# A residual that joins the expert sum on TensorE: x1 divided by the gate, fewer warm products, one bias product moved

## Chip, cores and metric

One Trainium2 chip, all 8 cores, each with its own 128 rows of the sequence. The metric is the device time of the slowest core in microseconds.

## What is computed

An adaptive-norm transformer block: grouped attention, then a layer of 8 experts of which 2 count for each row. Cut to what matters here:

```python
x = x + ga * attention(layernorm(x) * (1 + ca) + sa)          # this is x1 below
h = layernorm(x) * (1 + cb) + sb                              # h2
logits = h @ router_weight.T + router_bias
scores = softmax over the two largest logits, 0 elsewhere
gate, up = split(h @ gate_up_proj[e] + gate_up_proj_bias[e])   # for each expert e
act = (clip(up, -7, 7) + 1) * min(gate, 7) * sigmoid(1.702 * min(gate, 7))
x = x + gb * sum_e scores[:, e] * (act @ down_proj[e] + down_proj_bias[e])
```

The gates are held away from zero: `gb = sign(gb) * max(|gb|, 0.25)`. So x1 / gb exists, and `x1 + gb * s` equals `gb * (x1 / gb + s)`.

## The kernel before

All engines run programs of their own, written out by hand, and meet only in semaphores. Each core computes keys and values of all 1024 rows, and queries, attention and experts for its own 128 (8 key tiles of 128 rows, 4 groups of 4 heads, D = 256 in two halves of 128).

**Attention.** Per group, TensorE makes scores, ScalarE their exponentials, TensorE the sum with the values (`values`), ScalarE copies that out (L483, `attention_out`), TensorE adds the parts (`head_rows`, L981), and VectorE normalises (`normalise_heads`, L678 a reciprocal of 4 columns, L680 a multiplication). For two groups together TensorE transposes (`attention_rows`, L988), VectorE copies the columns out (L686) and TensorE multiplies with the gated output weights (`project_out`, L1001). Bank 0 then holds x1, residual included. Between its heads' normalisations VectorE also casts the expert weights of experts 4 to 7 to their high parts (`gu_high_part`, L691, in the batches HIGH_AT_DVE), from which GpSimd makes the low parts (`gu_low_part`, L368). GpSimd makes the gates themselves much earlier (last step L384).

**Second norm.** VectorE takes the statistics of bank 0 (L564 to L571), GpSimd the inverse deviation (L326), ScalarE copies x1 to SBUF (L511), VectorE makes x1n (L575, called from L740). TensorE transposes x1n (L1073), half to bank 7 and half to bank 2; ScalarE and VectorE scale and shift a half each into h2T (L517, L743), then make its high and low part for the experts (L520, L746, L749). TensorE makes the logits (L1081), VectorE ranks them.

**Warm products.** `keep_warm(bank, n)` (L832) issues n products of 128x128 whose result nobody reads. In the trace every float32 product is two pieces, so n warm products are 2n pieces. Around the second norm there are 4, 1, 5 and 5 of them.

**Experts.** `gate_up_bias(e)` (L1065) starts expert e's bank with its bias, `gate_up(e)` (L1096, L1097, L1101) adds six products of 512 columns. The biases of experts 0 to 4 are issued ahead of the norm's transposes, that of expert 5 behind the logits, those of 6 and 7 in their own `gate_up`. After `gate_up(3)` the scores are transposed (L1129) into bank 0, columns 256 to 383, and ScalarE copies them to SBUF (L553). For each expert ScalarE makes the tanh and the scaled up half (L527, L532), VectorE the activation (L792, L800, L804), TensorE its transpose (`activation_rows`, L1110, bank 7), ScalarE the copy (L539) and TensorE the down products (L1119) that add up in bank 0. They are started by the product of the transposed scores with the down biases (L1137, start flag).

**The end.** VectorE multiplies bank 0 with the gate (L816), then adds x1 (L819), and the result is stored (L307).

Of the kernel before, what the change touches and what calls it, by code (L numbers as in the profile page):

```python
# [10 lines left out]
ALU = mybir.AluOpType  # L11
# [5 lines left out]
P = 128  # L17
T = 1024
D = 256
# [7 lines left out]
EXPERTS, INNER = 8, 256  # L27
# [41 lines left out]
GU_AHEAD = 6  # L69
# [8 lines left out]
def adaln_block(nc, first, x, wmod_a, wmod_b, wqkv, rows, wout, rwt, bgu, bdown, wgu, wdown, out):  # L78

    with ExitStack() as ctx:  # L80
        def sb(name, shape, dt=F32):
            return ctx.enter_context(nc.sbuf_tensor(name, shape, dt))
# [7 lines left out]
        ident = first_sb[:, C:C + P]  # L90
# [13 lines left out]
        b_down = sb("b_down", [EXPERTS, D])  # L104
# [16 lines left out]
        def w_down(e):  # L121
# [13 lines left out]
        w_mod_a = sb("w_mod_a", [P, C, 2 * D])  # L135
        gate_sign, gate_mag = (w_mod_a[:, i, :].rearrange("p (b d) -> p b d", b=2) for i in range(2))
        gates = sb("gates", [P, 2, D])


        stats = sb("stats", [P, KT + 1, 6])  # L140
# [32 lines left out]
        score = sb("score", [P, EXPERTS])  # L173
# [3 lines left out]
        scoreT = sb("scoreT", [EXPERTS, P])  # L177
# [10 lines left out]
        x_biased, out_bias, x1 = (x_sb[:, t, :] for t in (1, 2, 3))  # L188
        x1n = gates_raw[:, 0, :]
        h2T = attn_raw[:, 0, 0:D].rearrange("p (c t) -> p c t", c=C)  # L190
        out_sb = attn_raw[:, 0, D:2 * D]
# [5 lines left out]
        ps = ctx.enter_context(nc.psum_tensor("ps", [P, 8, BLK], F32))  # L197
# [14 lines left out]
        gates_full, gates_evac, gate_step, gates_ready, wout_gated, x_biased_ready = map(  # L212
            sem, ("gates_full", "gates_evac", "gate_step", "gates_ready", "wout_gated", "x_biased_ready"))
# [12 lines left out]
        proj_full, x1_ready = map(sem, ("proj_full", "x1_ready"))  # L226

        h2_act, h2_dve, logit_full, router_step, top_ready, equal_ready, top_exp, score_ready, scoreT_full, scoreT_ready = map(
            sem, ("h2_act", "h2_dve", "logit_full", "router_step", "top_ready", "equal_ready", "top_exp", "score_ready",
                  "scoreT_full", "scoreT_ready"))  # L230
# [1 line left out]
        gu_hi, gu_hi_dve, gu_lo, h2_hi_act, h2_hi_dve, h2_lo = map(sem, ("gu_hi", "gu_hi_dve", "gu_lo", "h2_hi_act", "h2_hi_dve", "h2_lo"))  # L232
        gu_full, tanh_ready, up_scaled, glu_ready, up_ready, act_ready, aT_full, aT_ready = map(
            sem, ("gu_full", "tanh_ready", "up_scaled", "glu_ready", "up_ready", "act_ready", "aT_full", "aT_ready"))
        down_done, out_gated, out_ready, bounds_ready = map(sem, ("down_done", "out_gated", "out_ready", "bounds_ready"))


        MISC = [("shift", 0, 0)]
# [162 lines left out]
        def _(act):  # L401
# [148 lines left out]
            tanh_of(3)  # L550
            scaled_up(3)
            act.wait_ge(scoreT_full, 1)
            nc.scalar.copy(scoreT[:, :], ps[0:EXPERTS, 0, 2 * P:3 * P]).then_inc(scoreT_ready, 1)  # L553
            for e in range(EXPERTS):
                activation_out(e)
                if e + EXPERT_BUFS < EXPERTS:
# [4 lines left out]
        def _(dve):  # L561
# [12 lines left out]
            def normalise(t, of, to):  # L574
                nc.vector.tensor_scalar(to, of, mean_var[:, t, 0:1], rstd[:, t:t + 1],  # L575
                                        ALU.subtract, ALU.mult).then_inc(xn_dve, 1)
# [95 lines left out]
            def normalise_heads(u):  # L672

                dve.wait_ge(misc_full, misc_count(("norm", u)))
                if u:
                    dve.wait_ge(misc_free, misc_count(("norm", u - 1)))
                heads = ps[:, 7, 0:HPG * VW].rearrange("p (h w) -> p h w", w=VW)
                nc.vector.reciprocal(rden[:, :], heads[:, :, HD]).then_inc(norm_step, 1)  # L678
                dve.wait_ge(norm_step, u + 1)
                nc.vector.tensor_tensor(attn[:, u, :, :], heads[:, :, 0:HD],  # L680
                                        rden[:, :].rearrange("p (h a) -> p h a", a=1).to_broadcast([P, HPG, HD]),
                                        ALU.mult).then_inc(misc_free, 1)

            def attention_columns(c):
                dve.wait_ge(misc_full, misc_count(("attnT", c)))
                nc.vector.tensor_copy(attnT[:, c, :], ps[:, 7, 0:P]).then_inc(misc_free, 1)  # L686

            def gu_high_part(i):
                e, c = divmod(i, C)
                dve.wait_ge(gu_in[e // 2], 16)  # L690
                nc.vector.tensor_copy(gu_high[:, e, c, :], w_gu[e // 2][:, e % 2, c, :]).then_inc(gu_hi_dve, 1)  # L691
# [30 lines left out]
                    normalise_heads(0)  # L722
            for i in HIGH_AT_DVE[0]:
                gu_high_part(i)
            for u in range(1, G - 1):
                normalise_heads(u)
                if u == G - 2:
                    attention_columns(0)
                for i in HIGH_AT_DVE[u]:
                    gu_high_part(i)  # L730
# [7 lines left out]
            dve.wait_ge(rstd_ready, PAIRS + 1)  # L738
            dve.wait_ge(x1_ready, 1)
            normalise(KT, x1[:, :], x1n[:, :])  # L740
            dve.wait_ge(mod_b_ready, 1)
            dve.wait_ge(xT_full, HALVES + 1)
            nc.vector.tensor_scalar(h2T[:, 1, :], ps[:, 2, 0:P], scale_b[:, 1:2], shift_b[:, 1:2], ALU.mult,  # L743
# [69 lines left out]

            dve.wait_ge(down_done, EXPERTS)
            dve.wait_ge(gates_ready, 1)
            nc.vector.tensor_tensor(out_sb, ps[:, 0, 0:D], gates[:, 1, :], ALU.mult).then_inc(out_gated, 1)  # L816
            dve.wait_ge(out_gated, 1)
            dve.wait_ge(x1_ready, 1)
            nc.vector.tensor_tensor(out_sb, out_sb, x1, ALU.add).then_inc(out_ready, 1)  # L819

        @block.tensor
        def _(pe):
# [6 lines left out]
            def keep_warm(bank, times):  # L829

                for _ in range(times):
                    nc.tensor.matmul(ps[:, bank, 0:P], warm[:, :], warm[:, :], start=True, stop=True)  # L832
# [213 lines left out]
            pe.wait_ge(max_done, HALVES * H)  # L1046
            project_out(0)
            head_rows(G - 1)
            keep_warm(2, 4)
            attention_rows(1)  # L1050
            keep_warm(2, 1)
            project_out(1).then_inc(proj_full, 1)
# [1 line left out]
            def gate_up_bias(e):  # L1054

                bank = GU_BANKS[e % len(GU_BANKS)]
                if e == 0:
                    pe.wait_ge(bgu_ready, 2)
                    pe.wait_ge(pick_ready, 1)
                    pe.wait_ge(exp_done, score_step(G, 0, 0))  # L1060
                    pe.wait_ge(attn_evac, G)
                if e >= len(GU_BANKS):
                    pe.wait_ge(glu_ready, e - len(GU_BANKS) + 1)
                    pe.wait_ge(up_scaled, e - len(GU_BANKS) + 1)
                nc.tensor.matmul(ps[:, bank, :], pick[:, e, :], b_gu[:, :], start=True, stop=False)  # L1065


            for e in range(GU_AHEAD - 1):
                gate_up_bias(e)
            keep_warm(2, 5)  # L1070
            pe.wait_ge(xn_dve, PAIRS + 1)
            for c in range(C):
                last = nc.tensor.transpose(ps[:, (7, 2)[c], 0:P], x1n[:, c * P:(c + 1) * P], ident)  # L1073
            last.then_inc(xT_full, 1)
            pe.wait_ge(x1_ready, 1)
            keep_warm(0, 5)
            pe.wait_ge(h2_act, 1)
            pe.wait_ge(h2_dve, 1)
            pe.wait_ge(rwt_in, 16)
            for c in range(C):  # L1080
                last = nc.tensor.matmul(ps[:, 7, 2 * P:2 * P + EXPERTS], h2T[:, c, :], rw_t[:, c, :], start=(c == 0),  # L1081
                                        stop=(c == C - 1))
            last.then_inc(logit_full, 1)
            gate_up_bias(GU_AHEAD - 1)

            def gate_up(e):
                bank = GU_BANKS[e % len(GU_BANKS)]
                if e >= GU_AHEAD:
                    gate_up_bias(e)

                pe.wait_ge(gu_lo, (e + 1) * C)
                if e == 0:
                    pe.wait_ge(h2_hi_act, 1)
                    pe.wait_ge(h2_hi_dve, 1)
                for c in range(C):
                    nc.tensor.matmul(ps[:, bank, :], h2_high[:, c, :], gu_high[:, e, c, :], start=False, stop=False)  # L1096
                    nc.tensor.matmul(ps[:, bank, :], h2_high[:, c, :], gu_low[e][:, c, :], start=False, stop=False)  # L1097
                if e == 0:
                    pe.wait_ge(h2_lo, 1)
                for c in range(C):  # L1100
                    last = nc.tensor.matmul(ps[:, bank, :], h2_low[:, c, :], gu_high[:, e, c, :], start=False, stop=(c == C - 1))  # L1101
                last.then_inc(gu_full, 1)

            def activation_rows(e):
                pe.wait_ge(act_ready, e + 1)

                if e:
                    pe.wait_ge(aT_ready, e)
                for c in range(IC):
                    last = nc.tensor.transpose(ps[:, 7, c * P:(c + 1) * P],  # L1110
                                               act_sb[:, e % EXPERT_BUFS, c * P:(c + 1) * P], ident)
                last.then_inc(aT_full, 1)
# [10 lines left out]
            for e in range(GU_AHEAD):  # L1123
                gate_up(e)
                if e == EXPERT_BUFS - 1:

                    pe.wait_ge(x1_ready, 1)
                    pe.wait_ge(score_ready, 1)
                    nc.tensor.transpose(ps[0:EXPERTS, 0, 2 * P:3 * P], score[:, :], ident).then_inc(scoreT_full, 1)  # L1129
            for e in range(EXPERTS):  # L1130
                activation_rows(e)
                if e + GU_AHEAD < EXPERTS:
                    gate_up(e + GU_AHEAD)
                if e == 0:
                    pe.wait_ge(bdown_in, 16)
                    pe.wait_ge(scoreT_ready, 1)
                    nc.tensor.matmul(ps[:, 0, 0:D], scoreT[:, :], b_down[:, :], start=True, stop=False)  # L1137
                if e:
                    down(e - 1)
            down(EXPERTS - 1)  # L1140
# [54 lines left out]
```

## Time and profile before

| | us |
|---|---|
| median of 3 runs (lowest, highest) | 95.8 (95.67, 96.03) |
| the profiled execution | 95.71 |
| span of its slowest core (core 3) | 93.9 |
| its TensorE matmul busy | 86.4, 537 instructions |
| its VectorE, ScalarE, GpSimd busy | 58.5, 48.0, 42.8 |

The span runs from the first to the last instruction of a core; some 1.8 us of the execution's time lie around it. Ends of matmuls are modelled and overlap, so the start of one piece to the start of the next tells more than its length. The chain of work that ended last is followed back from the last instruction to what released it, and its pieces are merged by line.

### The profile page before, as it was taken

What the parts mean: (1) busy time and instruction counts of PE and PEld (TensorE: products, weight loads), DVE (VectorE), ACT (ScalarE), POOL (GpSimd) and SP (SyncE); (2) the same over time, 40 slices, a digit from 0 to 9 for tenths busy, and PEclk for the clock granted to TensorE, in tenths of its full rate; (3) what the DMA queues carried; (4) which work ended last, traced back from release to release, by engine and by line L of the source; (5) the groups of instructions that cost most, each with busy time, mean ns of one, the idle gap of its engine ahead of it and who ended that gap; (6) DMA issues with size and microseconds to landing.
All of it is one profiled execution on the core that took longest, in us unless ns stands there. A gap on an engine that the chain in (4) does not pass through costs nothing.

```text
span 93.9 us, 1639 instructions; the slowest of 8 cores (92.5 to 93.9 us)
## 1 busy us (share of the span) xinstructions
PE 86.4 (92%) x537; PEld 67.1 (71%) x537; DVE 58.5 (62%) x167; ACT 48.0 (51%) x108; POOL 42.8 (46%) x46
## 2 busy tenths in 40 slices
PE   5999499999989999999999999999999999999960
PEld 5999498979968986446745437267998787788840
DVE  0560787597898899799768370843485793347120
ACT  5000223584686899897559778420232634436310
POOL 7931321200099979999998898393200000000000
PEclk9999999999999999999999999999999999999997
DMA  2699998988999202992000000000000000000001
GB/s 52 116 80 232 372 204 255 383 331 328 349 311 293 105 3 59 415 311 108 0 7 0 0 0 0 0 3 7 0 0 0 0 0 0 0 3 0 0 0 56
DMA packets 2648, 10.29 MB, mean 110 GB/s; under 512 B 440, under 2 KB 704, under 8 KB 1744
## 3 DMA queue, kind: packets, MB, share of 16 engines
q1 hardware_dynamic: 2640, 10.19, 35.4%
q8 instruction: 4, 0.07, 0.3%
q14 instruction: 4, 0.03, 0.1%
HBM read 10.06 MB, written 0.13 MB: 109 GB/s over the span
## 4 chain that ended last, share of the span: by engine, by line
PE 69%; DMA 9%; ACT 9%; DVE 7%; issue 2%; SPq 1%; DVEq 0%
DMA w_mod_a<-in_wmod_a 9%; PE ps L973 8%; PE ps L959 8%; PE ps L1119 7%; PE ps L832 5%; PE ps L927 4%; PE ps L870 4%; PE ps L981 4%; PE ps L1096 4%; PE ps L1101 4%; PE ps L1097 4%; DVE neg_half L669 4%; ACT probs L475 4%; PE ps L826 3%; PE ps L1065 2%
## 5 line engine op out<-in xcount | busy, mean ns | idle before, releaser
L669 DVE TENSOR_REDUCE neg_half<-ps 128x1 f32<-128x512 f32 x32 | 20.4, 684 | 2.9 <-PE ps L927 2.7
L475 ACT ACTIVATE probs<-ps 128x512 f32<-128x512 f32 (+1 forms) x40 | 18.7, 526 | 4.5 <-PE ps L959 4.5
L832 PE MATMUL ps<-warm 128*128 128x128 f32 x108 | 15.6, 299 | 1.0 <-DVE warm L599 1.0
L832 PEld LDWEIGHTS ps<-warm 128*128 128x128 f32 x108 | 14.4, 211 | 1.1 <-DVE warm L599 1.0
L959 PE MATMUL ps<-queries,keys 128*128 128x512 f32 (+1 forms) x40 | 14.1, 411 | 0.4 <-ACT probs L475 0.4
L959 PEld LDWEIGHTS ps<-queries,keys 128*128 128x128 f32 x40 | 7.1, 188 | 7.6 <-ACT probs L475 4.2
L368 POOL TENSOR_TENSOR queries<-early,gu_high 128x512 fp32r<-128x512 f32 x8 | 10.8, 1374 | 2.7 <-DVE gu_high L691 2.7
L927 PE MATMUL ps<-keys,queries 128*128 128x512 f32 x32 | 11.5, 422 | 0.0
L326 POOL TENSOR_TENSOR rstd<-var_eps,minus_half 128x2 f32<-128x2 f32 (+1 forms) x5 | 3.7, 735 | 10.8 <-DVE var_eps L571 10.8
L973 PE MATMUL ps<-probs,v_op 128*32 128x512 f32 x64 | 8.3, 603 | 0.0
L411 ACT ACTIVATE early<-x_sb,minus_mean,rstd 128x256 f32<-128x256 f32 x4 | 2.4, 600 | 9.1 <-DVE minus_mean L588 9.1
L539 ACT COPY probs<-ps 128x256 f32<-128x256 f32 x8 | 3.0, 372 | 7.8 <-PE ps L1110 7.7
L792 DVE SCALAR_TENSOR_TENSOR probs<-probs,ps 128x256 f32<-128x256 f32 x8 | 3.3, 417 | 5.4 <-ACT probs L532 5.4
L1096 PE MATMUL ps<-gu_high,keys 128*128 128x512 f32 x16 | 6.4, 400 | 0.0
L927 PEld LDWEIGHTS ps<-keys,queries 128*128 128x128 f32 x32 | 5.8, 188 | 0.8 <-issue 0.2
L691 DVE CAST gu_high<-early 128x512 fp32r<-128x512 f32 x8 | 5.6, 747 | 0.0
L368 POOL TENSOR_TENSOR gu_low_own<-gu_first,gu_high 128x512 fp32r<-128x512 f32 x4 | 5.1, 1283 | 0.7 <-ACT gu_high L489 0.6
L981 PEld LDWEIGHTS ps<-first_sb,attn_raw 128*128 128x128 f32 x32 | 3.9, 191 | 1.6 <-ACT queries L466 0.9
L1101 PE MATMUL ps<-gu_high,keys 128*128 128x512 f32 x16 | 5.0, 394 | 0.0
L564 DVE BATCH_NORM_STATS2 stats<-x_sb 128x6 f32<-128x256 f32 x8 | 3.0, 416 | 3.2 <-DMA x_sb<-in_x 3.2
L336 POOL TENSOR_SCALAR b_gu_raw<-b_gu_raw 40x256 f32<-40x256 f32 x1 | 0.9, 854 | 8.8 <-PE ps L927 8.8
L527 ACT ACTIVATE probs<-ps 128x256 f32<-128x256 f32 x8 | 3.1, 388 | 3.0 <-PE ps L1101 3.0
(141 smaller groups left out, 168.2 us busy)
## 6 DMA issues: line engine op xcount, KB each, us to landing
early<-in_wgu SPq DMA_DIRECT2D x3, 1024.0 KB, 6.8
x_sb<-in_x SPq DMA_DIRECT2D x4, 256.0 KB, 8.3
w_mod_b<-in_wmod_b SPq DMA_DIRECT2D x1, 1024.0 KB, 10.4
gu_first<-in_wgu SPq DMA_DIRECT2D x1, 1024.0 KB, 12.6
w_mod_b<-in_wdown SPq DMA_DIRECT2D x1, 1024.0 KB, 6.4
gu_first<-in_wdown SPq DMA_DIRECT2D x1, 1024.0 KB, 7.8
w_mod_a<-in_wmod_a SPq DMA_DIRECT2D x1, 512.0 KB, 8.6
w_qkv<-in_wqkv SPq DMA_DIRECT2D x1, 384.0 KB, 8.6
```

Source lines behind the costliest of these rows:

```text
L368: nc.gpsimd.tensor_tensor(gu_low[e][:, c, :], w_gu[e // 2][:, e % 2, c, :], gu_high[:, e, c, :].bitcast(F32), ALU.subtract).then_inc(gu_lo, 1)
L475: nc.scalar.activation(probs[:, quad % PROB_BUFS, kt % 4, cols], ps[:, MAX_BANKS + n % SCORE_BANKS, cols], ACT.Exp, scale=1.0 / HD).then_i ...
L669: nc.vector.tensor_reduce(neg_half[:, n, half:half + 1], ps[:, at % MAX_BANKS, :], AXIS_X, ALU.max, negate=True).then_inc(max_done, 1)
L691: nc.vector.tensor_copy(gu_high[:, e, c, :], w_gu[e // 2][:, e % 2, c, :]).then_inc(gu_hi_dve, 1)
L832: nc.tensor.matmul(ps[:, bank, 0:P], warm[:, :], warm[:, :], start=True, stop=True)
L927: nc.tensor.matmul(ps[:, at % MAX_BANKS, :], q_max[:, g, i, :], k_op[:, g // 2, half * BLK:(half + 1) * BLK], start=True, stop=True).then_ ...
L959: nc.tensor.matmul(ps[:, MAX_BANKS + n % SCORE_BANKS, cols], k_op[:, u // 2, kt * P:(kt + 1) * P], q_exp[:, u, heads, :].rearrange("p i t ...
L973: last = nc.tensor.matmul(ps[j * VW:(j + 1) * VW, 6, :], v_op[:, 4 * part + j, u, :], probs[:, quad % PROB_BUFS, j, :], start=(part == 0), ...
L981: last = nc.tensor.matmul(ps[:, 7, i * VW:i * VW + SUMS], attn_raw[:, u % 2, i * P:(i + 1) * P], add_parts, start=True, stop=True)
L1096: nc.tensor.matmul(ps[:, bank, :], h2_high[:, c, :], gu_high[:, e, c, :], start=False, stop=False)
L1101: last = nc.tensor.matmul(ps[:, bank, :], h2_low[:, c, :], gu_high[:, e, c, :], start=False, stop=(c == C - 1))
L1119: last = nc.tensor.matmul(ps[:, 0, 0:D], actT[:, e % 2, c, :], w_down(e)[:, c, :], start=False, stop=(e == EXPERTS - 1 and c == IC - 1))
```

## The change

x1 is divided by the second gate and becomes the first term of the sum in bank 0, so that one multiplication with the gate gives the output. VectorE gets a reciprocal of the gate (in attention, behind its first batch of casts) and a multiplication with x1 (in the second norm, behind x1n and ahead of its half of h2T). TensorE gets one product of the identity with the quotient, with the start flag, ahead of the logits. VectorE's last addition goes. Warm products: 4 become 2, 5 become 4, 5 become 1. The bias of expert 5 moves from behind the logits into `gate_up(5)`. Since bank 0 is now in use, the transposed scores go to bank 7, and the first transposes of the experts wait until they are copied.

```diff
+        inverse_gate = sb("inverse_gate", [P, D])
+        x1_by_gate = sb("x1_by_gate", [P, D])
...
-            nc.scalar.copy(scoreT[:, :], ps[0:EXPERTS, 0, 2 * P:3 * P]).then_inc(scoreT_ready, 1)
+            nc.scalar.copy(scoreT[:, :], ps[0:EXPERTS, 7, 2 * P:3 * P]).then_inc(scoreT_ready, 1)
...
             for i in HIGH_AT_DVE[0]:
                 gu_high_part(i)
+            dve.wait_ge(gates_ready, 1)
+            nc.vector.reciprocal(inverse_gate[:, :], gates[:, 1, :]).then_inc(inverse_ready, 1)
             for u in range(1, G - 1):
                 normalise_heads(u)
...
             normalise(KT, x1[:, :], x1n[:, :])
+            dve.wait_ge(inverse_ready, 1)
+            nc.vector.tensor_tensor(x1_by_gate[:, :], x1[:, :], inverse_gate[:, :], ALU.mult).then_inc(x1_by_ready, 1)
...
-            nc.vector.tensor_tensor(out_sb, ps[:, 0, 0:D], gates[:, 1, :], ALU.mult).then_inc(out_gated, 1)
-            dve.wait_ge(out_gated, 1)
-            dve.wait_ge(x1_ready, 1)
-            nc.vector.tensor_tensor(out_sb, out_sb, x1, ALU.add).then_inc(out_ready, 1)
+            nc.vector.tensor_tensor(out_sb, ps[:, 0, 0:D], gates[:, 1, :], ALU.mult).then_inc(out_ready, 1)
...
             head_rows(G - 1)
-            keep_warm(2, 4)
+            keep_warm(2, 2)
             attention_rows(1)
...
-            keep_warm(2, 5)
+            keep_warm(2, 4)
             pe.wait_ge(xn_dve, PAIRS + 1)
...
             pe.wait_ge(x1_ready, 1)
-            keep_warm(0, 5)
+            keep_warm(0, 1)
+            pe.wait_ge(x1_by_ready, 1)
+            nc.tensor.matmul(ps[:, 0, 0:D], ident, x1_by_gate[:, :], start=True, stop=False)
             pe.wait_ge(h2_act, 1)
...
-            gate_up_bias(GU_AHEAD - 1)
 
             def gate_up(e):
                 bank = GU_BANKS[e % len(GU_BANKS)]
-                if e >= GU_AHEAD:
+                if e >= GU_AHEAD - 1:
                     gate_up_bias(e)
...
-                if e:
+                if e == 0:
+                    pe.wait_ge(scoreT_ready, 1)
+                else:
                     pe.wait_ge(aT_ready, e)
...
-                    nc.tensor.transpose(ps[0:EXPERTS, 0, 2 * P:3 * P], score[:, :], ident).then_inc(scoreT_full, 1)
+                    nc.tensor.transpose(ps[0:EXPERTS, 7, 2 * P:3 * P], score[:, :], ident).then_inc(scoreT_full, 1)
...
-                    pe.wait_ge(scoreT_ready, 1)
-                    nc.tensor.matmul(ps[:, 0, 0:D], scoreT[:, :], b_down[:, :], start=True, stop=False)
+                    nc.tensor.matmul(ps[:, 0, 0:D], scoreT[:, :], b_down[:, :], start=False, stop=False)
```

## Rows read from the trace of the kernel before

**Rows 1.** The page's first line: span of the slowest core and of all.
```profile
span 93.9 us, 1639 instructions; the slowest of 8 cores (92.5 to 93.9 us)
```

**Rows 2.** Chain that ended last, core 3, second norm: start us, us, what.
```profile
63.19 0.99 PE ps L832 x8
...
66.52 1.11 PE ps L832 x10
...
67.85 1.12 PE ps L832 x10
...
69.31 0.34 PE ps L1065
69.65 0.23 PE ps L1096
```

**Rows 3.** Timeline, core 3, normalisation to column copy, both times: start, us, engine, line.
```profile
58.89 0.23 DVE L680 TENSOR_TENSOR attn<-ps,rden 128x64 f32<-128x64 f32 x1
...
59.17 0.14 PEld L988 LDWEIGHTS ps<-first_sb,attn 128*128 128x128 f32 x1 [0.41 <-DVE attn L680]
...
59.54 0.29 DVE L686 COPY attnT<-ps 128x128 f32<-128x128 f32 x1 [0.42 <-PE ps L988]
...
63.44 0.22 DVE L680 TENSOR_TENSOR attn<-ps,rden 128x64 f32<-128x64 f32 x1
...
64.32 0.29 DVE L686 COPY attnT<-ps 128x128 f32<-128x128 f32 x1 [0.65 <-PE ps L988]
```

**Rows 4.** Timeline, core 3, from x1n to the logits' weights.
```profile
66.93 0.41 DVE L575 TENSOR_SCALAR gates_raw<-x_sb,mean_var,rstd 128x256 f32<-128x256 f32 x1 [0.69 <-POOL rstd L326]
...
67.96 0.41 DVE L743 TENSOR_SCALAR attn_raw<-ps,scale_b,shift_b 128x128 f32<-128x128 f32 x1 [0.62 <-PE ps L1073]
67.97 0.46 ACT L517 ACTIVATE attn_raw<-ps,shift_b,scale_b 128x128 f32<-128x128 f32 x1 [1.67 <-PE ps L1073]
...
68.69 0.53 PEld L1081 LDWEIGHTS ps<-rw_t,attn_raw 128*128 128x128 f32 x4
```

**Rows 5.** Timeline, core 3, VectorE and GpSimd from the gates on; idle before in brackets.
```profile
41.43 1.28 POOL L384 TENSOR_TENSOR gates<-w_mod_a 128x512 f32<-128x512 f32 x1
...
53.17 0.18 DVE L678 RECIPROCAL rden<-ps 128x4 f32<-128x4 f32 x1 [1.83 <-PE ps L981]
...
60.24 1.42 POOL L368 TENSOR_TENSOR queries<-early,gu_high 128x512 fp32r<-128x512 f32 x1 [1.97 <-DVE gu_high L691]
...
66.32 0.57 POOL L326 TENSOR_TENSOR rstd<-var_eps,minus_half 128x1 f32<-128x1 f32 x1 [2.03 <-DVE var_eps L571]
```

**Rows 6.** VectorE's groups by form: the reciprocals, xcount | busy us, mean ns.
```profile
L678 DVE RECIPROCAL rden<-ps 128x4 f32<-128x4 f32 x4 | 0.7, 183 | 6.1 <-PE ps L981 6.1
...
L778 DVE RECIPROCAL kept_sum<-kept_sum 128x1 f32<-128x1 f32 x1 | 0.2, 162 | 0.0
```

**Rows 7.** Timeline, core 3: scores' copy, first and last activation and their transposes.
```profile
75.91 0.24 ACT L553 COPY scoreT<-ps 8x128 f32<-8x128 f32 x1
...
77.74 0.37 PEld L1110 LDWEIGHTS ps<-first_sb,probs 128*128 128x128 f32 x2
...
86.88 0.43 DVE L804 SCALAR_TENSOR_TENSOR probs<-probs 128x256 f32<-128x256 f32 x1
...
88.54 0.32 PEld L1110 LDWEIGHTS ps<-first_sb,probs 128*128 128x128 f32 x2
```

**Rows 8.** Chain that ended last, core 3, its end.
```profile
89.11 1.74 PE ps L1119 x8
...
90.87 0.44 DVE attn_raw L816
...
91.33 0.42 DVE attn_raw L819
```

**Rows 9.** Stretches of core 3: us, busy by engine, granted clock, DMA share, GB/s.
```profile
0.50:1.00 0.50, 0.00 (x0) 0.00 (x0) 0.17 (x1) 0.27 (x1) 0.28 (x2) 1.00 0.00 0
...
93.00:93.90 0.90, 0.00 (x0) 0.00 (x0) 0.00 (x0) 0.00 (x0) 0.00 (x0) 0.50 0.05 15
```

More of the change, by code:

```diff
@@ L234, in adaln_block @@
             sem, ("gu_full", "tanh_ready", "up_scaled", "glu_ready", "up_ready", "act_ready", "aT_full", "aT_ready"))
-        down_done, out_gated, out_ready, bounds_ready = map(sem, ("down_done", "out_gated", "out_ready", "bounds_ready"))
+        down_done, inverse_ready, x1_by_ready, out_ready, bounds_ready = map(
+            sem, ("down_done", "inverse_ready", "x1_by_ready", "out_ready", "bounds_ready"))
         MISC = [("shift", 0, 0)]
```

## Prediction

> **What bounds the kernel now.** I read the page first: the slowest core spans 93.9 us, and all eight lie between 92.5 and 93.9 [rows 1]. The profiled execution took 95.71 us, so 1.81 us lie around its span; the median of the three runs is 95.8, or 0.09 more.
>
> Then I read the chain in order of time, from the last softmax unit on, because every edit that could shorten it lies there. Two things are to be seen. In the second norm (62 to 70 us) the chain runs over warm products: 8, 10 and 10 pieces of them, two pieces to a product [rows 2]. Work that computes nothing stands on the path only if it delays something real, and the chain by itself does not say how much it does. From gate_up(0) at 69.65 us [rows 2] to the end of the last product at 89.11 + 1.74 = 90.85 us the chain stays on TensorE, through all experts, and after that come two VectorE operations in a row and the store [rows 8]. So a microsecond taken from the start of gate_up(0) comes off the end, and so does whatever is taken behind 90.85.
>
> **The change part by part.** The sum is made on core 3, the slowest.
>
> Two of four warm products ahead of attention_rows(1). The heads' normalisation ends at 63.44 + 0.22 = 63.66 and the column copy behind the transpose starts at 64.32: 0.66 us. The same pair two microseconds earlier, with no warm product between, took 58.89 + 0.23 = 59.12 to 59.54: 0.42 us [rows 3]. The difference, 0.24, is what four products cost. The two that stay are 4 of the 8 pieces of 0.99 us that begin at 63.19, thus over at about 63.69 [rows 2], just when the normalisation hands over (0.05 after its end, as the weight load at 59.17 does behind 59.12 [rows 3]). I take 0.22, between 0.15 and 0.24.
>
> One of five warm products ahead of the transposes of x1n. x1n ends at 66.93 + 0.41 = 67.34, and VectorE starts on the transposed tile at 67.96: 0.62 us [rows 4]. Without warm products I expect the 0.42 of [rows 3] and one more piece for the second transpose, 1.11 / 10 = 0.11 [rows 2], thus 0.53. Gain 0.09, between 0 and 0.12. All ahead of x1n (statistics, deviation on GpSimd) moves with the first gain and is not changed.
>
> Four of five warm products ahead of the logits, and the new product. h2T ends on ScalarE at 67.97 + 0.46 = 68.43, but the weights for the logits are loaded at 68.69 [rows 4], 0.26 later where a hand-over takes 0.05 [rows 3]. So 0.21 are owed to the ten pieces of 1.12 us [rows 2]. In their place stand one warm product (0.22), the wait for x1_by_gate and one product with the identity over 256 columns, two pieces of 1.74 / 8 = 0.22 [rows 8], thus 0.44. Counting from x1n's new end, 67.34 - 0.22 = 67.12: VectorE begins the new multiplication by 67.17 and ends it by 67.59 (0.42, as the last addition takes [rows 8]). Hand-over to TensorE is 67.64; the warm product ends at about 67.62; the new product at about 68.08. h2T is now due at 68.43 - 0.31 = 68.12 and TensorE may take it at 68.17. So the new product fits, with some 0.1 to spare, and the gain is 0.21, between 0.05 and 0.25.
>
> The same multiplication stands on VectorE ahead of its half of h2T. That half is due at 67.96 - 0.31 = 67.65, and VectorE is free at 67.59. Cost nothing, with 0.06 of cover; if the cover is gone, what is late is h2T's second half and, behind it, its high part, the low part and the logits: at most the 0.42 of the operation.
>
> The sixth bias product. It stands 0.34 in the chain behind the logits, the expert product after it 0.23 [rows 2]; the first product behind the logits pays the extra 0.11 whichever it is. So gate_up(0) starts 0.23 earlier, and gate_up(5) pays 0.23 again. Net zero for the end. It could only gain if the experts waited for anything in between, and they don't.
>
> The reciprocal on VectorE, 128x256, is not in the trace. From below: an ordinary operation of 256 columns takes 0.41 [rows 4]. From above: reciprocal takes 183 ns for 4 columns and 162 for one [rows 6], 7 ns per column, thus 0.16 + 256 x 0.007 = 1.95 us, rounded to 2. I take 2, since the nearest rows are of the same operation. The gates are ready at 41.43 + 1.28 = 42.71, so that wait is long met. VectorE idles 1.83 before normalise_heads(1) [rows 5], so some 0.2 to 0.3 are pushed behind it: the three casts behind it, and the low parts that GpSimd makes from them. GpSimd's next low part waits for VectorE until 60.24 anyway, after 1.97 idle [rows 5]. Cost nothing, with 1.83 + 1.97 = 3.8 of cover; behind that GpSimd idles another 2.03 before the deviation of x1, and only that one is on the path.
>
> The Trainium skill, in VectorE: DVE Perf Modes, section "First, the fixed hardware budget", says that a reciprocal runs an iterative divide with a repeat count of 8. By that page my estimate for 256 columns at 0.96 GHz (the figure is in Trainium Kernel Development and Optimization, section "NeuronCore Architecture") would be 2.1 us. A plain price of 0.41 would stay inside the 1.83 and move nothing behind it; by the page 0.3 of it comes out on the casts. The end is the same by both.
>
> The transposed scores go to bank 7, and activation_rows(0) waits for their copy. The copy ends at 75.91 + 0.24 = 76.15, while the transposes are loaded at 77.74 [rows 7]. The copy moves by some 0.7, the transposes by 0.5, so 1.6 of slack stay. Behind that wait stand all remaining experts; it costs nothing. The wait that goes, ahead of the bias of the down projection, has long been met too. That product loses its start flag and nothing else.
>
> The end. The last product ends at 90.85; now VectorE begins at 90.87 and ends its second operation at 91.33 + 0.42 = 91.75 [rows 8]. One operation remains, to 90.87 + 0.42 = 91.29. Gain 0.46, between 0.42 and 0.48: nothing can hide here.
>
> **Sum:** 0.22 + 0.09 + 0.21 + 0.46 = 0.98. Against the profiled execution 95.71 - 0.98 = 94.73; against the median 94.82. I forecast 94.8.
>
> Does the stream behind gate_up(0) keep up? The activation of the last expert is ready at 86.88 + 0.43 = 87.31 and is loaded for the transpose at 88.54 [rows 7], 1.23 later; what feeds it (tanh, scaled up) is released by TensorE itself and moves with it. DMA moves nothing that this stage lacks. I find no fixed date.
>
> **The rivals.**
> (a) The new operations take the place of the stall: multiplication or identity product come later than in my count, which has only 0.06 and 0.1 of cover. If VectorE's half of h2T is pushed by the whole 0.42 less 0.06, the window gives 0.52 - 0.36 = 0.16 and the end 0.46: 95.71 - 0.62 = 95.1. For it: a small cover, and a second semaphore wait before the multiplication. Against: only one operation of known length (0.42) goes between, and the stall behind it was one of 0.6 [rows 4].
> (b) Only the end counts: the experts have a hidden date, and what is won before comes back as a wait of TensorE on the activations. 95.71 - 0.46 = 95.25, thus 95.3 by the median. Against it: the 1.23 of slack above, at its smallest for the last expert.
> (c) Slower than before: the clock. Fourteen pieces of work are gone from a stretch that holds the full clock; if TensorE falls to the lower level in or behind the norm, its products there take twice as long. One expert's six products of 0.23 take 1.4 [rows 2]; at half the clock 2.8. From two experts on (2.8 lost against 0.98 won) the kernel is slower: 95.71 - 0.98 + 2.80 = 97.5. The point from which it decides is a loss of 0.98 plus 0.5, a little over one expert. The trace speaks against: before any TensorE work, at 0.50 to 1.00 us, the granted clock is 1.00, and 0.50 is shown only at 93.00 to 93.90, over 2 us behind the last product [rows 9]. The change adds idle pieces of 0.1 to 0.2 us, none near 2.
> The rule that speaks for (c) is in the Trainium skill, TensorE: Matmul & The Clock Gate, section "What's actually happening": the slow level is the default and activity releases it. By it fewer warm products mean less activity; what this case's rows show of a fall is the one behind the end.
> (d) The reciprocal, or what it does to GpSimd's products beside it, takes more than the cover of 3.8 us. Then the last low parts are late, and from 3.8 + 2.03 = 5.8 us on the deviation of x1 too. At 6.5 us the end would be 0.7 later: 95.4. For it only the distance from 4 columns to 256.
>
> **How the numbers follow.** Forecast (94.4 to 95.1 with the bounds of its terms: gains of 0.62 to 1.09 against 95.71, and 0.2 for the runs) 0.74; (a) 0.11; (b) 0.06; (c) 0.05; (d) 0.02; the rest, 0.02, nothing won for a reason not seen (95.7). The range takes in (a) and (b): 94.4 to 95.3. A measurement of this kernel tells about 0.5% from no change, that is 95.3. Faster by more: forecast, (a) and most of (b), 0.90; within 0.5%: what is left of (b), (d) and the rest, 0.05; slower: (c), 0.05.
>
> **What would show it.** Warm pieces 108 to 94, TensorE instructions 537 to 525. From the normalisation to the column copy 0.42 to 0.46; from x1n's end to VectorE's half of h2T about 0.53, with the new multiplication wholly inside; no idle TensorE between the identity product and the logits beyond 0.1; from x1n's end to gate_up(0) shorter by 0.5 (0.3 of it gained, the rest the bias), last product 0.52 earlier against the second half of attention, one VectorE operation behind it. A reciprocal of about 2 us near 51 us. I am wrong if VectorE's h2T follows the multiplication without a gap, if the identity product ends later than h2T, if TensorE shows idle pieces among the experts, or if the granted clock is below 1.00 anywhere before 90 us.

## Result and profile after

| | before | changed |
|---|---|---|
| time, 20 runs, median (us) | 95.9 | 95.75 |
| ratio of undisturbed runs | 1 | 0.9923 [0.9906, 0.994] |
| profiled execution (us) | 95.71 | 95.12 |
| span of the slowest core (us) | 93.9 | 93.3 (core 0) |
| TensorE instructions | 537 | 525 |

The ratio leaves out the runs in which a core's TensorE clock had fallen; both medians still hold them, so they lie closer together. Of 95.9 us, 0.77% is 0.74 us, with 0.58 to 0.90 as its interval. I had forecast 0.98. My range was 94.4 to 95.3: 95.9 less 0.74 is 95.16 and lies in it, and so does the profiled 95.12; the median over all runs, 95.75, does not.

Spans begin and end with the start of each core, so I compare the second norm and what follows from one anchor: the start of the last heads' reciprocal (L678 before, L681 after). On all eight cores of a kernel these distances agree within 0.05 us.

| us from the anchor, median of 8 cores | before | changed | won, in all |
|---|---|---|---|
| statistics of x1 start | 2.18 | 2.01 | 0.17 |
| x1n starts | 3.70 | 3.53 | 0.17 |
| VectorE's half of h2T starts | 4.74 | 4.55 | 0.19 |
| logits' weights are loaded | 5.47 | 5.07 | 0.40 |
| second product of gate_up(0) starts | 6.49 | 5.86 | 0.63 |
| final multiplication starts | 27.65 | 27.26 | 0.39 |
| store is issued | 28.56 | 27.71 | 0.85 |

So 0.85 us are won behind the anchor. In the attention ahead of it nothing moved: from the first heads' reciprocal to the last it is 17.52 us before and 17.53 after. The start of the first one differs from core to core, by 1.4 us before and 1.7 after; the totals hold that too, the distances don't.

The chain of the changed kernel that ended last, core 0, against [rows 2, 8] (start us, us, what):

```profile
63.46 0.54 PE ps L836 x4
64.00 0.09 issue
64.09 0.32 PE ps L992
...
66.63 0.89 PE ps L836 x8
67.52 0.43 PE ps L1077 x2
67.95 0.22 PE ps L836 x2
68.17 0.43 PE ps L1082 x2
68.61 0.58 PE ps L1087 x4
69.19 0.34 PE ps L1101
...
76.41 0.23 PE ps L1069
...
90.76 0.02 issue
90.78 0.42 DVE attn_raw L823
```

The ten warm pieces ahead of the logits are now two, then the identity product (L1082, 0.43), and the logits (L1087). The sixth bias product (L1069) has gone to 76.41 at 0.23. One VectorE operation is left at the end.

The timeline of the same core, against [rows 3, 4]:

```profile
63.72 0.22 DVE L683 TENSOR_TENSOR attn<-ps,rden 128x64 f32<-128x64 f32 x1
64.06 0.14 PEld L992 LDWEIGHTS ps<-first_sb,attn 128*128 128x128 f32 x1 [0.25 <-DVE attn L683]
...
64.43 0.29 DVE L689 COPY attnT<-ps 128x128 f32<-128x128 f32 x1 [0.49 <-PE ps L992]
...
67.04 0.41 DVE L578 TENSOR_SCALAR gates_raw<-x_sb,mean_var,rstd 128x256 f32<-128x256 f32 x1 [0.69 <-POOL rstd L329]
67.36 0.42 DVE L747 TENSOR_TENSOR x_by_gate<-x_sb,inverse_gate 128x256 f32<-128x256 f32 x1
67.50 0.20 PEld L1077 LDWEIGHTS ps<-first_sb,gates_raw 128*128 128x128 f32 x2 [0.18 <-DVE gates_raw L578]
...
68.06 0.41 DVE L750 TENSOR_SCALAR attn_raw<-ps,scale_b,shift_b 128x128 f32<-128x128 f32 x1 [0.28 <-PE ps L1077]
68.07 0.46 ACT L520 ACTIVATE attn_raw<-ps,shift_b,scale_b 128x128 f32<-128x128 f32 x1 [1.66 <-PE ps L1077]
...
68.58 0.52 PEld L1087 LDWEIGHTS ps<-rw_t,attn_raw 128*128 128x128 f32 x4 [0.37 <-ACT attn_raw L520]
```

Four things are to be seen. From the normalisation's end (63.94) to the column copy (64.43) it is 0.49, not 0.66 and not 0.42. From x1n's end (67.45) to VectorE's half of h2T (68.06) it is 0.61, as good as the 0.62 of before, although the path that loads TensorE's weights now sat idle for 0.18 ahead of the load. The logits' weights are loaded 0.05 behind ScalarE's h2T (68.07 + 0.46 = 68.53), as fast as the first hand-over of [rows 3]. And the new multiplication starts 0.32 behind x1n's start, 0.09 before x1n's end: here VectorE overlapped two operations of which neither needs the other.

VectorE around the reciprocal of the gate, against [rows 5]:

```profile
51.53 1.74 DVE L729 RECIPROCAL inverse_gate<-gates 128x256 f32<-128x256 f32 x1
...
53.44 0.18 DVE L681 RECIPROCAL rden<-ps 128x4 f32<-128x4 f32 x1 [0.18 <-PE ps L985]
```

It took 1.74 us and fitted into the idle stretch of 1.83 by itself, with 0.18 left. The Trainium skill's rule in VectorE: DVE Perf Modes, "First, the fixed hardware budget", of a divide with a repeat count of 8, led me to an estimate of 2.1. The measured 1.74 us is below that and below the 1.95 that I had from [rows 6]: with the 0.16 of a reciprocal of one column taken off it is 6.2 ns per column, where the step from one column to four had given 7. It is more than four times a plain operation's 0.41.

### The profile page after: what moved, and what is told of

The parts are those of the page before. It is cut to its first block, busy times and chain, and to the rows that moved or that the text cites. A ratio compares the mean times of both kernels' runs of the same rounds, so it can differ in the third digit from the quotient of the medians.

```text
span 93.3 us, 1615 instructions; the slowest of 8 cores (91.6 to 93.3 us)
## 1 busy us (share of the span) xinstructions
PE 86.3 (92%) x525; PEld 66.3 (71%) x525; DVE 59.6 (64%) x168; ACT 48.0 (51%) x108; POOL 42.8 (46%) x46
## 4 chain that ended last, share of the span: by engine, by line
PE 69%; DMA 9%; ACT 9%; DVE 6%; issue 2%; SPq 1%; DVEq 0%
DMA w_mod_a<-in_wmod_a 9%; PE ps L977 8%; PE ps L963 8%; PE ps L1126 7%; PE ps L931 4%; PE ps L874 4%; PE ps L985 4%; PE ps L1101 4%; PE ps L1102 4%; PE ps L1106 4%; DVE neg_half L672 4%; ACT probs L478 4%; PE ps L836 3%; PE ps L830 3%; PE ps L1117 2%
## 5 line engine op out<-in xcount | busy, mean ns | idle before, releaser
L836 PE MATMUL ps<-warm 128*128 128x128 f32 x94 | 14.5, 308 | 1.0 <-DVE warm L602 1.0
L836 PEld LDWEIGHTS ps<-warm 128*128 128x128 f32 x94 | 13.2, 219 | 1.1 <-DVE warm L602 1.0
L985 PE MATMUL ps<-first_sb,attn_raw 128*128 128x17 f32 x32 | 4.1, 262 | 0.5 <-ACT queries L469 0.2
```

The source lines that it names most:

```text
L985: last = nc.tensor.matmul(ps[:, 7, i * VW:i * VW + SUMS], attn_raw[:, u % 2, i * P:(i + 1) * P], add_parts, start=True, stop=True)
```

## Experiments

Each kernel runs beside the kernel before. The totals of these runs scatter, so that most intervals of the ratio are 2 to 6% wide and decide nothing; the verdicts rest on distances from the anchor, on all eight cores of each trace. The multiplication twice, the reciprocal twice, and the warm products 0, 4, 1 and 2, 4, 0 have a trace each and no ratio.

**The join alone** (`e1`), as an edit of the changed kernel:

```diff
-            keep_warm(2, 2)
+            keep_warm(2, 4)
...
-            keep_warm(2, 4)
+            keep_warm(2, 5)
...
-            keep_warm(0, 1)
+            keep_warm(0, 5)
...
             last.then_inc(logit_full, 1)
+            gate_up_bias(GU_AHEAD - 1)
...
-                if e >= GU_AHEAD - 1:
+                if e >= GU_AHEAD:
```

> The join alone: reciprocal, multiplication, identity product and the single operation at the end, but the warm products (4, 5, 5) and the sixth bias product as before. My theory, that the join shortens only the end and its product is paid for by the warm products it replaces: from normalise_heads(3)'s reciprocal to the load of the logits' weights 5.47 us become 5.90 (identity product 0.43 behind five warm products), the end is 0.46 shorter, time the same as before, within 0.1 us. Rival, the join is the whole gain: 0.4 to 0.5 us faster than before. Rival, the reciprocal costs what it pushes behind it: 0.2 to 0.3 us slower than before, and more than 10.06 us from normalise_heads(1) to normalise_heads(3).

Measured: ratio 0.9936 [0.984, 1.003]. Logits' load at 5.80 (5.90 expected; on core 0 the load begins at 68.70, while the identity product, 68.48 to 69.08, still runs), second product of gate_up(0) 6.93 against 6.49, final multiplication 28.07 against 27.65, store 28.53 against 28.56. The join buys 0.45 at the end and pays 0.43 for its product: by itself it is worth 0.03 us. The second to the last head reciprocal stays at 10.05, so the reciprocal costs nothing. "The join is the whole gain" has fallen.

**The warm products alone** (`e2`), on the kernel before:

```diff
-            keep_warm(2, 4)
+            keep_warm(2, 2)
...
-            keep_warm(2, 5)
+            keep_warm(2, 4)
...
-            keep_warm(0, 5)
+            keep_warm(0, 1)
```

> The kernel before with only its warm products cut to 2, 4 and 1; no join, bias as before. My theory: 0.17 us in front of the head transpose, 0.01 in front of x1n's transposes and 0.21 in front of the logits are won, 0.39 us faster than before (ratio 0.996), and every microsecond of it reaches the last down product. Rival, warm products cost nothing where TensorE waits anyway: no change. Rival, the experts have a fixed date: TensorE shows a new wait among the experts and its last product does not move.

Measured: ratio 1.02 [0.988, 1.053], which decides nothing. Statistics 2.01, logits' load 5.07, final multiplication 27.24, store 28.15: 0.41 us earlier than before, in the places that I expected. From the logits' load to the final multiplication it is 22.17 us here and 22.18 before, so the experts keep no fixed date. The rows of core 0 that carry it:

```profile
66.28 0.46 ACT L517 ACTIVATE attn_raw<-ps,shift_b,scale_b 128x128 f32<-128x128 f32 x1 [1.66 <-PE ps L1073]
...
66.79 0.52 PEld L1081 LDWEIGHTS ps<-rw_t,attn_raw 128*128 128x128 f32 x4 [0.60 <-ACT attn_raw L517]
```

TensorE's load path was idle for 0.60 before that load. In the changed kernel the identity product runs in exactly that hole. So 0.03 (join alone) and 0.41 (warm products alone) make 0.44, and both together give 0.85: the other 0.41 to 0.43 is the identity product, which is free only once the warm products are out of its way.

**The bias product back behind the logits** (`e3`), on the changed kernel:

```diff
             last.then_inc(logit_full, 1)
+            gate_up_bias(GU_AHEAD - 1)
...
-                if e >= GU_AHEAD - 1:
+                if e >= GU_AHEAD:
```

> The changed kernel with the sixth bias product back behind the logits. My theory, that its place is worth nothing: gate_up(0) 0.23 us later, gate_up(5) 0.23 shorter, time as the changed kernel, 0.7 to 0.85 us faster than before. Rival, the earlier start of the experts is worth 0.23 at the end: only 0.5 to 0.6 faster than before.

Measured: ratio 0.997 [0.980, 1.013]. Second product of gate_up(0) at 6.09 instead of 5.86, final multiplication 27.24 (27.26), store 27.69 (27.71). The start of the experts moved by 0.23, the end by nothing.

**Fewer and more warm products** (`e4`: 0, 5, 0; `e8`: 0, 4, 1; `e7`: 2, 4, 0), all on the changed kernel:

```diff
             head_rows(G - 1)
-            keep_warm(2, 2)
+            keep_warm(2, 0)
...
-            keep_warm(2, 4)
+            keep_warm(2, 5)
...
-            keep_warm(0, 1)
+            keep_warm(0, 0)
```

> The changed kernel with 0, 5 and 0 warm products instead of 2, 4 and 1. My theory after the result: the transpose of the heads takes 0.42 us from normalisation to column copy instead of 0.49, x1n's transposes take 0.61 to 0.62 whether 5 or 4 warm products stand ahead of them, and the logits' load comes 0.05 after h2T as with one; 0.07 us faster than the changed kernel. Rival, as I predicted: five products ahead of x1n cost 0.09 over four. Rival, the clock: without warm products the granted clock falls below 1.00 between 62 and 90 us on some core and the kernel is a microsecond or more slower.

Measured: ratio 1.005 [0.986, 1.024]. On the four cores whose clock was 1.00 from 60 us on (0, 1, 3, 6): head transpose 0.48, the same as with two products, so no 0.07 are to be had; x1n to h2T 0.62 with five against 0.60 to 0.61 with four; logits' load 0.05 behind h2T; store at 27.73 to 27.74. On the other four (2, 4, 5, 7) the clock fell at 64 to 65 us. Core 2, in stretches of one microsecond (length, busy by engine, granted clock, DMA):

```profile
62.00:63.00 1.00, 0.46 (x5) 0.36 (x4) 0.41 (x2) 0.00 (x0) 1.00 (x2) 1.00 0.00 0
63.00:64.00 1.00, 0.75 (x4) 0.59 (x5) 0.29 (x1) 0.00 (x0) 0.56 (x1) 1.00 0.00 0
64.00:65.00 1.00, 1.00 (x4) 0.79 (x4) 0.24 (x1) 0.00 (x0) 0.00 (x0) 0.54 0.00 0
65.00:66.00 1.00, 1.00 (x4) 0.81 (x3) 0.53 (x3) 0.37 (x1) 0.32 (x1) 0.50 0.00 0
66.00:67.00 1.00, 1.00 (x5) 0.81 (x4) 0.71 (x2) 0.00 (x0) 0.26 (x1) 0.50 0.00 0
67.00:68.00 1.00, 1.00 (x9) 1.00 (x8) 0.04 (x1) 0.00 (x0) 0.00 (x0) 0.75 0.00 0
68.00:69.00 1.00, 0.99 (x8) 0.59 (x6) 0.33 (x1) 0.32 (x1) 0.00 (x0) 1.00 0.00 0
```

TensorE was busy 0.46 and 0.75 in the two microseconds ahead of the fall, then ran some three at half the clock, 1.2 GHz, with the products queued behind each other. Its store came at 29.26 from the anchor instead of 27.71: 1.55 us, nearly twice what the whole change wins. On the other three it came at 29.27 to 29.33. On none of the five cores that fell in this run and the next does the fall begin later than 2.12 us behind the anchor, where x1n starts only at 3.54. So the missing products ahead of the logits cannot have caused it; of what these two runs leave out, only the products ahead of the head transpose lie before it.

> The changed kernel with no warm product between the heads' parts and their transpose (0, 4, 1). In the run with 0, 5, 0 the granted clock fell to 0.50 at 64 to 68 us on four cores, and was full on the others. Theory, that the gap ahead of the heads' transpose does it: the fall is seen here too on some cores at about 64 us, and there the last product comes 1 to 1.6 us later. Rival, it is the missing product ahead of the logits: the clock stays at 1.00 here.

> The changed kernel with no warm product ahead of the identity product (2, 4, 0). Theory, that only the gap ahead of the heads' transpose matters for the clock: 1.00 on all cores from 60 to 90 us, and times within it as in the changed kernel (logits' load at 5.07 from the last head reciprocal). Rival, the missing product ahead of the logits: the clock falls at 64 to 69 us on some cores.

Measured: with 0, 4, 1 the clock fell on core 1, to 0.52 at 65 us, and its store came at 29.11; on the other seven it was 1.00 from 60 to 90 us. With 2, 4, 0 it was 1.00 there on all eight, and the distances are those of the changed kernel (load 5.07, store 27.71). So it is the gap ahead of the head transpose that matters. With no warm product TensorE is idle for 0.62 to 0.63 us there, on all 16 cores; with two it is idle for 0.09 (the ends of its pieces are modelled). Over all traces of this study: with no warm product there 5 of 16 cores fell, at 64 to 65 us; with two, none of 80 (ten traces); with four, none of 16. The Trainium skill, TensorE: Matmul & The Clock Gate, "What's actually happening", says that throttled is the default state and activity releases it. The 5 of 16 against 0 of 96 agree with that, though eleven cores with the same idle stretch kept their clock.

**The multiplication twice** (`e5`):

```diff
             nc.vector.tensor_tensor(x1_by_gate[:, :], x1[:, :], inverse_gate[:, :], ALU.mult).then_inc(x1_by_ready, 1)
+            nc.vector.tensor_tensor(mult_again[:, :], x1[:, :], inverse_gate[:, :], ALU.mult).then_inc(mult_again_ready, 1)
```

> The changed kernel with the multiplication of x1 by the inverse gate done twice in a row on VectorE (the second into a tile of its own, unused). My theory, that it is hidden with 0.28 us of cover (VectorE idle before its half of h2T in the changed kernel): the second one, 0.34 us behind the first, pushes VectorE's half of h2T by 0.06 to 0.15 us, and the logits' load, which ScalarE's half sets, by 0.0 to 0.1. Rival, that VectorE's operation stands on the path in full: 0.34 to 0.42 us later.

Measured, core 0:

```profile
67.14 0.42 DVE L749 TENSOR_TENSOR x_by_gate<-x_sb,inverse_gate 128x256 f32<-128x256 f32 x1
...
67.47 0.41 DVE L750 TENSOR_TENSOR mult_again<-x_sb,inverse_gate 128x256 f32<-128x256 f32 x1
...
67.82 0.41 DVE L753 TENSOR_SCALAR attn_raw<-ps,scale_b,shift_b 128x128 f32<-128x128 f32 x1
```

Nothing moved: 0.60 from x1n to h2T, logits' load 5.07, store 27.71. A second operation costs 0.33 to 0.35 of VectorE's time, not 0.42, and just fits. I had expected 0.06 to 0.15 on h2T and missed: the cover was at least the whole 0.33.

**The reciprocal twice** (`e12`):

```diff
             nc.vector.reciprocal(inverse_gate[:, :], gates[:, 1, :]).then_inc(inverse_ready, 1)
+            nc.vector.reciprocal(inverse_again[:, :], gates[:, 1, :]).then_inc(inverse_again_ready, 1)
```

> The changed kernel with its reciprocal of the gate done twice (the second into a tile of its own, unused), 1.7 us more on VectorE at 51 us. My theory, that there is 3.8 us of cover and 3.5 are used: normalise_heads(1) comes 1.7 us later, the casts and GpSimd's low parts behind it too, but normalise_heads(3), the deviation of x1 and the store keep their places (10.06 from the second to the last head reciprocal becomes 8.4, 27.71 stays). Rival: casts and GpSimd's products collide in a new way and the deviation of x1 or the last heads come 0.2 to 1.7 us later.

Measured, core 0:

```profile
50.79 1.74 DVE L731 RECIPROCAL inverse_gate<-gates 128x256 f32<-128x256 f32 x1
52.46 1.69 DVE L732 RECIPROCAL inverse_again<-gates 128x256 f32<-128x256 f32 x1
54.07 0.11 DVE L683 RECIPROCAL rden<-ps 128x4 f32<-128x4 f32 x1
...
59.77 1.41 POOL L373 TENSOR_TENSOR queries<-early,gu_high 128x512 fp32r<-128x512 f32 x1 [0.78 <-DVE gu_high L696]
```

From the second to the last head reciprocal 8.67 us instead of 10.05, so normalise_heads(1) came 1.4 later (I had expected 1.7, but 0.18 of idle was left); GpSimd's idle stretch ahead of the next low part shrank from 1.98 to 0.78; the last heads (17.53 behind the first) and the store (27.71) stayed. Both parts of the cover are real: VectorE's first, then GpSimd's.

**Padding the bias product** (`e6`, again as `e11`). The product of scores and down biases has 8 rows among neighbours of 128:

```diff
-        b_down = sb("b_down", [EXPERTS, D])
+        b_down = sb("b_down", [P, D])
...
-        scoreT = sb("scoreT", [EXPERTS, P])
+        scoreT = sb("scoreT", [P, P])
...
-            sp.dma_start(b_down[:, :], bdown).then_inc(bdown_in, 16)
+            sp.wait_ge(down_zero, 2)
+            sp.dma_start(b_down[0:EXPERTS, :], bdown).then_inc(bdown_in, 16)
...
-            nc.scalar.copy(scoreT[:, :], ps[0:EXPERTS, 7, 2 * P:3 * P]).then_inc(scoreT_ready, 1)
+            act.wait_ge(down_zero, 2)
+            nc.scalar.copy(scoreT[0:EXPERTS, :], ps[0:EXPERTS, 7, 2 * P:3 * P]).then_inc(scoreT_ready, 1)
...
             nc.vector.memset(warm[:, :], 1.0).then_inc(warm_ready, 1)
+            nc.vector.memset(b_down[:, :], 0.0).then_inc(down_zero, 1)
+            nc.vector.memset(scoreT[:, :], 0.0).then_inc(down_zero, 1)
```

> The changed kernel, with the transposed scores and the down biases padded with zero rows from 8 to 128, so that their product uses all rows like its neighbours. In the changed kernel that product and the transposes behind it take 0.62 + 0.37 us where 0.43 + 0.22 would do. If the 8 rows make the gaps: 0.34 us less from the logits' load to the last down product, 1.1 to 1.2 us faster than before. Rival, the gaps come from the waits at that place: no change against the changed kernel.

Measured: ratio to the kernel before 0.984 [0.969, 0.9985]. The product of scores and biases and the transposes behind it in the chain, first of the changed kernel (core 0), then of the padded one (core 4):

```profile
79.89 0.62 PE ps L1143 x2
80.51 0.37 PE ps L1117 x2
```

```profile
80.25 0.43 PE ps L1148 x2
80.69 0.22 PE ps L1122 x2
```

The store comes at 27.36 instead of 27.71, 0.35 us earlier (27.33 to 27.38 on the eight cores). The 8 rows made the gaps. The Trainium skill, TensorEngine Tiling (Array Packing), "Key Properties", says that a change of tiling mode drains TensorE. The 0.19 us more from the start of the product to the transposes and the 0.15 more behind them would agree with that; no run here shows that 8 rows are such a change, or separates a drain from other costs of a short operand.

> The changed kernel with padded scores and biases once more, for its total: 0.35 us faster than the changed kernel (store at 27.36 after the last head reciprocal), 1.1 to 1.2 us faster than before. Rival: what the padding adds at the start (two fills on VectorE, a wait in the DMA queue) takes some of it back, 0.2 us or less over the changed kernel.

Measured: ratio 0.980 [0.964, 0.9965], and the store at 27.37. Both intervals lie below one; neither is narrow enough to give the padding's own share of the total, or what its two fills and the wait for them cost at the start.

**The changed kernel once more** (`e10`):

> The changed kernel once more, beside its neighbours on one chip. From the traces of eight cores the store is issued 0.85 us earlier after the last head reciprocal than before (27.71 against 28.56): 0.7 to 0.85 us faster than before. Granted clock 1.00 on all cores from 60 to 90 us. Rival, that two warm products are already too few: a fall at 64 us on some core.

Measured: ratio 1.002 [0.995, 1.009], where I had expected 0.7 to 0.85 us. This total contradicts the first one, and it is no measurement of the change: in all 12 of its runs the clock had fallen on some core, against 13 of 17 of the kernel before. In its trace the store is at 27.71 and the clock 1.00 from 60 to 92 us on all cores, but 0.65 and 0.50 at 12 to 16 and 16 to 20 us on core 0, and core 1 fell at 13 us too. So the 0.74 us of the total rest on the first measurement alone; the 0.85 of the traces are seen again here.

**A longer warm start** (`e9`), the padded kernel with 34 instead of 30 products. On some cores where the clock fell early, TensorE had waited for the weights of the modulation, and I took that wait for the cause. Core 6 of the run with the warm products alone:

```profile
1.04 9.16 PE L832 MATMUL ps<-warm 128*128 128x128 f32 x60 [1.04 <-DVE warm L599]
11.57 0.58 PE L826 MATMUL ps<-silu_rep,w_mod_a 128*128 128x1 f32 x4 [1.37 <-DMA w_mod_a<-in_wmod_a]
...
13.00:14.00 1.00, 1.00 (x6) 1.00 (x6) 0.93 (x5) 0.28 (x1) 0.00 (x0) 0.50 0.91 152
```

> The padded kernel with 34 instead of 30 warm products at its start. In several runs TensorE waited over 1 us for w_mod_a behind the 30, and the granted clock was 0.5 to 0.8 at 12 to 20 us on those cores. Theory: four more (0.9 us) cover that wait; the clock stays at 1.00 at 12 to 20 us on all eight cores, and the time of an undisturbed run is the same within 0.3 us. Rival: they delay the first products by 0.3 to 0.9 us wherever w_mod_a is in early, and the kernel is that much slower.

Measured: ratio 0.988 [0.979, 0.997]. The clock still fell on one core at 12 to 20 us in the trace, so the theory as written has fallen; over its 6 runs it fell in 2, against 7 of 12 for the padded kernel with 30 (4 of 6 on the same chip). Its runs with a mean clock of 0.997 or more on every core took 95.13 to 95.31 us, those of the padded kernel 94.41 to 95.20: they look slower by some 0.3. Whether the trade pays stays open with so few runs. The cause that I had named does not hold up over all traces either. The clock fell at 12 to 20 us on 16 of 112 cores. Ahead of the fall TensorE had idle stretches of 2.1 to 2.4 us on four of them, but none above 0.3 on three others (core 0 of `e8`, core 6 of `e4`, core 1 of `e12`), and cores 3, 4, 5 and 7 of `e12` waited 1.34 to 1.62 us for the weights and kept their clock. What starts the early fall stays open.

## Why the prediction was right, and where it was not

Sign and range held, and the mechanism in all steps but one; the sum was 0.98, the traces show 0.85, the totals 0.74 [0.58, 0.90]. By its terms:

- **Head transpose, 0.22 forecast, 0.17 measured.** I took 0.42 as the floor from the other pair of [rows 3]. The floor at this place is 0.49, with two products and with none. The weights are loaded 0.12 behind the normalisation instead of 0.05, even when TensorE has been idle for 0.62. Why that hand-over is longer here I can't say.
- **x1n's transposes, 0.09 forecast, 0.01 measured.** This step failed. I built the undelayed time from one transpose plus a warm piece (0.42 + 0.11). TensorE was in fact ready just in time: with its load path idle the same way takes 0.61. A row of before that my count left out shows it; the first line below is the load for the head transpose, the second that for x1n:

```profile
63.90 0.14 PEld L988 LDWEIGHTS ps<-first_sb,attn 128*128 128x128 f32 x1
...
67.39 0.21 PEld L1073 LDWEIGHTS ps<-first_sb,gates_raw 128*128 128x128 f32 x2
```

  x1n ended at 67.34, so its load came 0.05 behind it: there was no delay to win back.
- **The logits, 0.21 forecast, 0.21 measured** (0.26 behind h2T becomes 0.05). The identity product fits in front, as I had counted.
- **VectorE's multiplication, no cost.** Right. The cover was larger than my 0.06: I had added full durations, and independent operations start 0.33 apart.
- **The sixth bias product, no net effect.** Right, to 0.02 us.
- **The reciprocal, 2 us and hidden.** Hidden it was, but shorter than my 1.95, rounded to 2. It took 1.74 and pushed nothing at all. The second layer of cover that I counted exists.
- **The scores in bank 7, no cost; the experts without a fixed date.** Right: from the logits' load to the final multiplication 22.19 after against 22.18 before.
- **The end, 0.46 forecast, 0.46 measured** (28.56 - 27.65 = 0.91 before, 27.71 - 27.26 = 0.45 after).

Of the rivals, (a), (b) and (d) did not happen. (c), the clock, did not happen at two warm products in or behind the norm in the ten traces that I have. But my case against it was weak. I pointed to a full clock before the first product and reckoned that gaps of 0.1 to 0.2 us could not matter; two products fewer, a gap of 0.62, and 5 of 16 cores fell, at 1.40 to 1.62 us each, about the 1.4 at which I had priced one expert at half the clock. The changed kernel stands one step from that edge.

My last sign of being wrong, a clock below 1.00 before 90 us, is not in the profiled execution, but it is in others. In 10 of the 20 executions of the changed kernel some core's mean granted clock was 0.982 or 0.965, and four of these took 98.2 to 98.65 us; of the kernel before, 6 of 20 took 96.9 to 97.35 us, and none longer. No trace shows where the clock fell in those ten. In the traces with two warm products all eight cores that fell did so at 12 to 20 us, ahead of the first thing that the change touches, so I hold the difference for chance; that is not shown.

The 0.85 of the traces lies within the interval of the total, 0.58 to 0.90, and I leave it there.

## What to carry to other kernels

Price a filler product by the hand-over behind it, not by its length: take the start of the load less the end of what it waited for, and subtract the 0.05 us of a free hand-over. For the logits that gave the 0.21 that was measured. At the other two places it would have given 0.19 (0.24 less 0.05) and 0, where 0.17 and 0.01 were measured; stringing together pieces of other places gave 0.22 and 0.09. Moving a term into the accumulation saves the operation at the end and costs its product, and the two cancelled here (0.45 us against 0.43) until the product had a hole of idle TensorE to run in. And before the last fillers are removed, look at the granted clock of every core in several traces: one step too far cost 1.40 to 1.62 us on the 5 of 16 cores that it hit, and nothing on the others.

## What I had not expected of the hardware

- A product with 8 rows between products of 128 cost 0.35 us more, itself and what stands behind it, than the same product padded with zero rows to 128.
- The clock fell core by core: in one execution four cores dropped to 1.2 GHz at 64 to 65 us and four did not, with the same program and the same idle stretch of 0.62 to 0.63 us. Three of the four that did not had had a fall at 12 to 19 us. Over both runs without a warm product there, none of the six cores with an early fall fell again, and five of the ten others did; whether that is more than chance is open.
- In ten of the fourteen traces the clock fell on one to three cores at 12 to 20 us, in work that this change does not touch. In `e10` the two cores concerned span 95.1 and 96.5 us against 92.6 to 93.4 of the others, more than this change wins.
